# Row maxima over single banks, and bf16 pieces stored once and repeated at the load, in a two-layer attention kernel

## The chip, the core and the metric

The kernel runs on one core of one Trainium2 chip. The core has TensorE (PE, with its weight loads as PEld), VectorE (DVE), ScalarE (ACT), GpSimd (POOL) and SyncE (SP), which issues most DMAs. The metric is the device time of one execution in microseconds.

## The reference

The program is a chain of blocks over x of shape 4 x 1024 x 128: a gated linear recurrence with a feed-forward layer, a mixture of 16 experts, an attention, a second attention with a mixture of 8 experts and two layer norms. The change lies in the two attentions. Each has 16 heads of 8 dimensions, rotary positions and an ordinary softmax:

```python
q = q * cos + _rotate_half(q) * sin
k = k * cos + _rotate_half(k) * sin
scores = jnp.einsum('bhqd,bhkd->bhqk', q, k) / sqrt(HD)
attn = jax.nn.softmax(scores, axis=-1)
ao = jnp.einsum('bhqk,bhkd->bhqd', attn, v)
```

## The kernel before

*Two stages per attention layer.* `attention_inputs` makes Q, K and V for all four batches; `attention` computes scores, softmax and output. All engines meet at a barrier between stages. Inside a stage each engine works through its own list in order, and semaphores tie the lists together.

*Pieces.* A float32 value of Q or K is split into three bf16 pieces (largest, rest, rest of the rest). A product of Q and K is a sum over six pairs of pieces, `TERMS`, so one head needs 6 x 8 = 48 rows of pieces, and three rows more in which Q holds the three pieces of the row's maximum and K holds -1. These 51 rows are the contraction of one matmul, which therefore gives the score less the maximum. `attention_inputs` stores the pieces to a scratch tensor in memory, `qk_parts`, row by row as the 51 rows want them (L803, 6 stores of 256 KB for each batch and each of Q and K, called a pair; the constant rows once, L795). `load_group` (L757) loads four heads, a group, of a batch into `qs` and `ks`, one DMA of 51 rows per head and tensor. There are 16 groups per layer.

*Q/K stage.* For each of 16 jobs per layer (batch, Q or K, half of 1024 positions) TensorE projects, VectorE rotates (L878 to L888), ScalarE rounds to the first piece (L956), GpSimd takes the rest (L926), ScalarE rounds to the second (L962), and VectorE makes the third (`last_piece`, L867, two jobs late). The pieces have buffers for three pairs; ScalarE waits in `first_piece` until the pair that used its buffer is stored. SyncE issues in order: the stores of batches 0 and 1, then the loads of groups 0 to 2, then the stores of batches 2 and 3.

*Attention stage.* A group is worked off in two halves (query positions 0 to 511, then 512 to 1023) of 8 steps each; a step is one tile of 128 keys for the four heads. In each step TensorE computes four score tiles (L1162), ScalarE exponentiates them (L1229), and TensorE weighs V with the step before (L1174) into the output bank. In between TensorE runs fills (L1140), which are the plain scores of a later group with queries on partitions: a unit is 128 queries of one head against 1024 keys, two matmuls into two banks, from which VectorE takes one maximum per row (L1252). Sixteen units make a half. `fill_plan` (L991) sets which fills go with which step: units run `LEAD` = 24 ahead of the scores, two per step, and before the first step these 24 are done alone. When a half's maxima are there, GpSimd splits them into pieces (L1046, L1048), TensorE turns them (`turn_max`, L1144, three steps ahead of the half that needs them), VectorE casts them into a row (L1258), and SyncE copies the row into `qs` (L1072). The fills use a ring of two slots of two banks (`M_BANK`, `NM`); a turn takes a slot too, and so does the output projection of a finished batch (`project`, L1150, added by VectorE at L1264).

*Outputs.* At the end of a half ScalarE copies the output bank (L1219), and SyncE moves numerators and denominators with eight DMAs (`move_out`, L1083, L1085). At the end of a batch (every fourth group) VectorE takes the reciprocal of the denominators (L1243), SyncE spreads it over the rows through memory (L1094, L1096), GpSimd multiplies (L1057), and the output is projected.

SyncE's list in a group is: moves of the previous group's half 0, row of maxima for half 0, moves of half 1, row of maxima for half 1, loads of the group three ahead.

Of the kernel before, what the change touches and what calls it, by code (L numbers as in the profile page):

```python
# [15 lines left out]
P = 128  # L16
NT = L // P
HALF = 512
# [10 lines left out]
TERMS = ((0, 0), (0, 1), (1, 0), (1, 1), (0, 2), (2, 0))  # L29
# [7 lines left out]
KM = GH * KT // P  # L37
EPS = 1e-5
# [712 lines left out]
def wait_for_pair(eng, t, layer, pair):  # L751

    uses = len(range(pair % PAIRS, 2 * B, PAIRS))
    eng.wait_ge(t["pair_stored"][pair % PAIRS], 16 * len(TERMS) * (layer * uses + pair // PAIRS + 1))


def load_group(sp, t, layer, a, g):  # L757

    b, h0, n = g // NG, (g % NG) * GH, g % NKF
    if g % NG == 0:  # L760
        for k in range(2):
            wait_for_pair(sp, t, layer, 2 * b + k)
    for j in range(GH):
        r = slice(KT * (j // KM), KT * (j // KM) + ROWS_QK)
        sp.dma_start(a["qs"][r, n, j % KM, :], t["parts"][b, 0, h0 + j, :, :]).then_inc(t["group_loaded"][n], 16)
        sp.dma_start(a["ks"][r, n, j % KM, :], t["parts"][b, 1, h0 + j, :, :]).then_inc(t["group_loaded"][n], 16)


def wait_for_group(eng, t, layer, g):

    eng.wait_ge(t["group_loaded"][g % NKF], 16 * 2 * GH * (GROUPS // NKF * layer + g // NKF + 1))


def attention_inputs(nc, t, w, layer, a):
# [7 lines left out]
    with stage(nc, "loaded", "row_set", "rows_stored", "mixed", "step", "var_ready", "std_ready", "tile_ready", "turned",  # L782
               "y_copied", "proj_done", "rot_a", "rot_used", "summed", "piece0", "rest", "piece1", "piece2", "v_done", "v_used", "cleared") as \
            (block, loaded, row_set, rows_stored, mixed, step, var_ready, std_ready, tile_ready, turned,
# [3 lines left out]
        def _(sp):  # L788
            sp.dma_start(t["cos"][:, :], a["cos_in"]).then_inc(loaded, 16)
            sp.dma_start(t["sin"][:, :], a["sin_in"]).then_inc(loaded, 16)  # L790
            if layer == 0:
                sp.wait_ge(row_set, 2)
                for b in range(B):
                    for k in range(2):
                        sp.dma_start(t["parts"][b, k, :, len(TERMS) * DH:, :],  # L795
                                     a["pieces"][k][0:HEADS, 0:1, :].to_broadcast([HEADS, PIECES, L]))\
                            .then_inc(rows_stored, 16)
            for b in range(B):
                for k in range(2):
                    pair = 2 * b + k  # L800
                    for i, term in sorted(enumerate(TERMS), key=lambda e: e[1][k]):
                        sp.wait_ge((piece0, piece1, piece2)[term[k]], NH * (pair + 1))
                        sp.dma_start(t["parts"][b, k, :, i * DH:(i + 1) * DH, :],  # L803
                                     a["pieces"][term[k]][:, pair % PAIRS, :]).then_inc(t["pair_stored"][pair % PAIRS], 16)
# [738 lines left out]
```

## Time and profile before

| | us |
|---|---|
| median of 3 runs | 2667.34 |
| the runs | 2661.61 to 2667.9 |
| profiled execution | 2658.51 |
| its span, first to last instruction | 2656.6 |
| VectorE busy | 2008.1 (76%) |
| TensorE busy | 2042.7 (77%) |
| ScalarE busy | 1502.8 (57%) |
| GpSimd busy | 546.6 (21%) |

The shares are means over very different stages, so a stage is read by itself: layer 0's Q/K stage ends at about 789 us and its attention at about 1475, layer 1's at about 1584 and 2271. In a profile row, "idle before <- X" is the time the engine stood still just ahead of the instruction and what ended it. SPq rows are DMA issues; their time is how long SyncE was held by the issue, not how long the data took.

### The profile page before, as it was taken

Reading aid. Unit: us, or ns where it says so; the run is one execution under the profiler, and the core shown is the slowest. Engines: PE = TensorE matmul, PEld = TensorE weight load, DVE = VectorE, ACT = ScalarE, POOL = GpSimd, SP = SyncE. Lnnn points to the kernel's source line nnn. Section 1 sums busy time; section 2 is a strip of 40 time slices with the busy share of each in tenths; the row PEclk is TensorE's granted clock in tenths of the full one; section 3 lists DMA queues with packets and bytes.
Section 4 is the critical chain, followed back from the end, with each engine's and each line's share of the span. In section 5 each row is a group of like instructions: output and inputs, shape, how many; then the busy total and the mean of one; then the engine's idle time right before and its main releaser. Section 6 shows DMA issues by size and latency. Waiting matters only on the chain. (4 is left out here: it accounts for less than half of the span.)

```text
span 2656.6 us, 46242 instructions
## 1 busy us (share of the span) xinstructions
PE 2042.7 (77%) x16904; PEld 965.7 (36%) x16904; DVE 2008.1 (76%) x3432; ACT 1502.8 (57%) x2914; POOL 546.6 (21%) x676
## 2 busy tenths in 40 slices
PE   6889873882439999999999549999999999259920
PEld 5668662772212222222222212222222222259920
DVE  6676666664758999999996659999999995476636
ACT  4434431241115988989889215988989898105510
POOL 2233220475620000000000120000000000006655
PEclk9899885696667999999999768999999999559965
DMA  4000000144340001011000340001100100302211
GB/s 183 0 0 0 0 15 24 46 96 79 114 145 15 25 29 35 23 35 31 23 22 11 103 146 15 31 23 35 31 28 31 34 12 10 108 8 69 68 50 54
DMA packets 93241, 120.14 MB, mean 45 GB/s; under 512 B 22896, under 2 KB 55792, under 8 KB 92784
## 3 DMA queue, kind: packets, MB, share of 16 engines
q1 hardware_dynamic: 84080, 99.11, 11.7%
q0 software_dynamic: 8960, 18.37, 3.2%
q8 instruction: 124, 2.03, 0.3%
q14 instruction: 77, 0.63, 0.1%
HBM read 69.18 MB, written 42.73 MB: 42 GB/s over the span
## 5 line engine op out<-in xcount | busy, mean ns | idle before, releaser
L1252 DVE TENSOR_REDUCE mx<-psum 128x1 f32<-128x1024 f32 x1024 | 1174.6, 1215 | 84.2 <-PE psum L1140 84.1
L1229 ACT ACTIVATE p<-psum 128x512 f32<-128x512 f32 x2048 | 1102.4, 596 | 125.2 <-PE psum L1162 90.1
L1140 PE MATMUL psum<-ks,qs 64*128 64x512 bf16 x2048 | 636.0, 393 | 104.1 <-PEq L84 70.3
L1174 PE MATMUL psum<-p,v_ext 128*32 128x256 f32 x8192 | 656.5, 392 | 42.2 <-ACT p L1229 42.1
L1162 PE MATMUL psum<-qs,ks 64*128 64x512 bf16 x2048 | 630.6, 383 | 1.5 <-ACT p L1229 1.1
L1174 PEld LDWEIGHTS psum<-p,v_ext 128*32 128x32 f32 x8192 | 162.5, 108 | 477.4 <-ACT p L1229 257.6
L1162 PEld LDWEIGHTS psum<-qs,ks 64*128 64x128 bf16 x2048 | 122.8, 94 | 403.8 <-ACT p L1229 367.5
L1046 POOL CAST m_near<-mx 128x16 bf16<-128x16 f32 x128 | 25.1, 196 | 1037.6 <-DVE mx L1252 1033.5
L604 ACT ACTIVATE hid<-psum,stage 128x128 f32<-128x128 f32 x448 | 132.1, 366 | 181.8 <-PE psum L574 181.8
L548 POOL DMA_INDIRECT x_in<-n_rows,token_of x152 | 167.8, 1104 | 249.6 <-POOLq L84 183.3
L1140 PEld LDWEIGHTS psum<-ks,qs 64*128 64x128 bf16 x2048 | 118.9, 94 | 161.0 <-DVE mx L1252 81.8
L644 POOL DMA_INDIRECT back<-answers,slot_of x128 | 133.5, 1043 | 93.3 <-issue 56.2
L627 DVE COPY stage<-ew 128x642 f32 (+1 forms) x152 | 96.2, 633 | 69.2 <-DVE y_out L619 63.4
L574 PE MATMUL psum<-x_t,stage 128*128 128x128 f32 x896 | 138.2, 291 | 9.3 <-DVE x_t L613 6.8
L584 PE MATMUL psum<-stage,hid 128*128 128x128 f32 x896 | 126.9, 278 | 0.6 <-ACT hid L604 0.6
L574 PEld LDWEIGHTS psum<-x_t,stage 128*128 128x128 f32 x896 | 115.0, 196 | 26.2 <-DVE x_t L613 24.6
L258 PE MATMUL psum<-y_high,w_high 128*128 128x512 f32 x256 | 106.2, 415 | 19.4 <-PEq L84 19.4
L584 PEld LDWEIGHTS psum<-stage,hid 128*128 128x128 f32 x896 | 114.1, 195 | 1.0 <-ACT hid L604 1.0
L332 POOL TENSOR_TENSOR gated<-state,qg 128x512 f32<-128x512 f32 x64 | 82.4, 1288 | 145.8 <-DVE qg L312 136.3
L258 PE MATMUL psum<-y_low,w_high 128*128 128x512 f32 x256 | 101.7, 397 | 0.0
L258 PE MATMUL psum<-y_high,w_low 128*128 128x512 f32 x256 | 101.4, 396 | 0.0
L299 DVE SCALAR_TENSOR_TENSOR kv<-psum,cols,v 128x512 f32<-128x512 f32 x64 | 48.0, 749 | 63.8 <-ACT v L284 51.9
(192 smaller groups left out, 2097.2 us busy)
## 6 DMA issues: line engine op xcount, KB each, us to landing
qs<-qk_parts SPq DMA_DIRECT2D x128, 102.0 KB
ks<-qk_parts SPq DMA_DIRECT2D x128, 102.0 KB
qk_parts<-piece__1 SPq DMA_DIRECT2D x48, 256.0 KB, 3.7
qk_parts<-piece__2 SPq DMA_DIRECT2D x48, 256.0 KB, 3.6
answers<-y_out SPq DMA_DIRECT2D x152, 64.0 KB, 1.5
ew<-in_moe SPq DMA_DIRECT2D x1, 5136.0 KB, 18.1
ew<-in_moe SPq DMA_DIRECT2D x1, 4624.0 KB, 14.6
n_rows<-xn SPq DMA_DIRECT2D x8, 512.0 KB, 3.2
```

Source lines behind the costliest of these rows:

```text
L258: last = pe.matmul(psum[:, n % BANKS, :], a[:, m, c * P:(c + 1) * P], t[y][:, h * HALF:(h + 1) * HALF], start=(k == 0), stop=(k == 2))
L548: pool.indirect_dma_start(t["x_in"][:, i % NX, :], None, t["n_rows"], bass.IndirectOffsetOnAxis(ap=t["token_of"][:, i:i + 1], axis=0))\
L574: last = pe.matmul(psum[:, 2 + i % 2, f * P:(f + 1) * P], t["stage"][:, i % NST, W1 + f * P:W1 + (f + 1) * P], t["x_t"][:, i % 2, :], star ...
L584: last = pe.matmul(psum[:, 4 + i % 2, 0:P], t["hid"][:, i % 2, f, :], t["stage"][:, i % NST, W2 + f * P:W2 + (f + 1) * P], start=(f == 0), ...
L604: act.activation(t["hid"][:, i % 2, f, :], psum[:, 2 + i % 2, f * P:(f + 1) * P], func, bias=t["stage"][:, i % NST, B1 + f:B1 + f + 1]).th ...
L627: dve.tensor_copy(t["stage"][:, i % NST, :], t["ew"][:, bass.ds(e, 1), :] .rearrange("p a c -> p (a c)")).then_inc(staged, 1)
L644: pool.indirect_dma_start(t["back"][:, b % 2, i, k, :], None, t["answers"], bass.IndirectOffsetOnAxis(ap=t["slot_of"][:, b * NT + i, k:k + ...
L1140: pe.matmul(psum[:, bank, :], a["qs"][r, g % NKF, j % KM, i * P:(i + 1) * P], a["ks"][r, g % NKF, j % KM, k * HALF:(k + 1) * HALF], start= ...
L1162: pe.matmul(psum[:, S_BANK + n % NS, :], a["ks"][r, g % NKF, j % KM, i * P:(i + 1) * P], a["qs"][r, g % NKF, j % KM, h * HALF:(h + 1) * HA ...
L1174: last = pe.matmul(psum[GR * j:GR * j + VW, O_BANK, q], t["v_ext"][:, b * NT + i, VE * (h0 + j):VE * (h0 + j) + VW], a["p"][:, (GH * s + j ...
L1229: act.activation(a["p"][:, n % NP, :], psum[:, S_BANK + n % NS, :], ACT.Exp, scale=DH ** -0.5)\
L1252: dve.tensor_reduce(a["mx"][:, g % 2, h, j, 0, c:c + 1], psum[:, bank:bank + 2, :].rearrange("p a c -> p (a c)"), AX.X, ALU.max)\
```

## The change

- *Pieces stored once.* `qk_parts` holds each piece once, three stores per pair instead of six. `load_group` repeats them while loading: per head three DMAs for Q (its piece i repeated 3 - i times, an array with a repeated dimension), three for K (pieces 0 to 2 - i, read across) and one for three blank rows, 28 per group instead of 8. The blank row is stored once; the -1 of K comes from the memset that clears `ks`.
- *Last pieces.* In layer 1 `last_piece` runs on GpSimd instead of VectorE.
- *Maxima.* Each of the two matmuls of a unit has a ring slot of one bank, four slots in all, and VectorE reduces 512 columns at a time into `mh`. One more reduction per half merges the pairs into `mx`, after which GpSimd splits them.
- *Plan.* `LEAD` is 26, and the maxima are turned four steps ahead.
- *Moves.* The four denominators of a half go in one DMA, ahead of the four numerators: five instead of eight.

```diff
+    done = t["group_loaded"][n]
     for j in range(GH):
-        r = slice(KT * (j // KM), KT * (j // KM) + ROWS_QK)
-        sp.dma_start(a["qs"][r, n, j % KM, :], t["parts"][b, 0, h0 + j, :, :]).then_inc(t["group_loaded"][n], 16)
-        sp.dma_start(a["ks"][r, n, j % KM, :], t["parts"][b, 1, h0 + j, :, :]).then_inc(t["group_loaded"][n], 16)
+        row = KT * (j // KM)
+        for i in range(PIECES):
+            many = PIECES - i
+            sp.dma_start(a["qs"][row:row + many * DH, n, j % KM, :], t["parts"][b, 0, h0 + j, i, :, :]
+                         .unsqueeze(1).to_broadcast([DH, many, L])).then_inc(done, 16)
+            sp.dma_start(a["ks"][row:row + many * DH, n, j % KM, :], t["parts"][b, 1, h0 + j, 0:many, :, :]
+                         .rearrange("m c l -> c m l")).then_inc(done, 16)
+            row += many * DH
+        sp.dma_start(a["qs"][row:row + PIECES, n, j % KM, :], t["blank"].to_broadcast([PIECES, L])).then_inc(done, 16)
...
-                    for i, term in sorted(enumerate(TERMS), key=lambda e: e[1][k]):
-                        sp.wait_ge((piece0, piece1, piece2)[term[k]], NH * (pair + 1))
-                        sp.dma_start(t["parts"][b, k, :, i * DH:(i + 1) * DH, :],
-                                     a["pieces"][term[k]][:, pair % PAIRS, :]).then_inc(t["pair_stored"][pair % PAIRS], 16)
+                    for i, made in enumerate((piece0, piece1, piece2)):
+                        sp.wait_ge(made, NH * (pair + 1))
+                        sp.dma_start(t["parts"][b, k, :, i, :, :], a["pieces"][i][:, pair % PAIRS, :])\
+                            .then_inc(t["pair_stored"][pair % PAIRS], 16)
...
-                    if n >= LATE:
-                        last_piece(n - LATE)
+                    if layer == 0 and n >= LATE:
+                        last_piece(dve, n - LATE)
...
+                    if layer and n >= LATE:
+                        last_piece(pool, n - LATE)
...
-M_BANK, NM = 3, 2
+M_BANK, NM = 3, 4
...
-LEAD = 24
+LEAD = 26
...
-                plan[STEPS * g + NT * h - 3].append(("turn_max", g, h, 0))
+                plan[STEPS * g + NT * h - 4].append(("turn_max", g, h, 0))
...
+                sp.dma_start(a["den"][r, h, :], a["o_raw"][DH:P:GR, h, :].rearrange("j (a c) -> j a c", a=DH))\
+                    .then_inc(moved[h], 16)
                 for j in range(GH):
                     r = DH * (GH * g0 + j)
-                    sp.dma_start(a["num"][r:r + DH, h * HALF:(h + 1) * HALF],
-                                 a["o_raw"][GR * j:GR * j + DH, h, :]).then_inc(moved[h], 16)
-                    sp.dma_start(a["den"][r:r + DH, h, :], a["o_raw"][GR * j + DH:GR * j + DH + 1, h, :]
-                                 .rearrange("p (a c) -> p a c", a=DH)).then_inc(moved[h], 16)
+                    sp.dma_start(a["num"][r:r + DH, c], a["o_raw"][GR * j:GR * j + DH, h, :]).then_inc(moved[h], 16)
...
                 if kind == "max":
                     i, j = place(u)
-                    h, c = divmod(i, TPH)
-                    dve.tensor_reduce(a["mx"][:, g % 2, h, j, 0, c:c + 1],
-                                      psum[:, bank:bank + 2, :].rearrange("p a c -> p (a c)"), AX.X, ALU.max)\
-                        .then_inc(used, 1)
+                    c = UH * (i // TPH) + TPH * j + i % TPH
+                    dve.tensor_reduce(a["mh"][:, g % 2, c, k:k + 1], psum[:, bank, :], AX.X, ALU.max).then_inc(used, 1)
+                    if (u % UH, k) == (UH - 1, 1):
+                        h = u // UH
+                        dve.wait_ge(used, n + 1)
+                        dve.tensor_reduce(a["mx"][:, g % 2, h, :, 0, :],
+                                          a["mh"][:, g % 2, UH * h:UH * (h + 1), :].rearrange("p (j i) k -> p j i k", j=GH),
+                                          AX.X, ALU.max).then_inc(merged, 1)
```

SyncE's list in an attention stage, before, from the last moves of a half over the row of maxima to the loads of a group (`xn` is the numerators' buffer, `den` the denominators'):

```order
L1083 DMA xn<-o_raw 8x512
L1085 DMA den<-o_raw 8x1x64
L1072 DMA qs<-m_row 3x4x128 x4
L765 DMA qs<-qk_parts 51x1024
L766 DMA ks<-qk_parts 51x1024
```

The same place now, with the seven loads of the group's first head:

```order
L1089 DMA den<-o_raw 32x1x64
L1093 DMA xn<-o_raw 8x512 x4
L1078 DMA qs<-m_row 3x4x128 x4
L769 DMA qs<-qk_parts 24x1x1024
L771 DMA ks<-qk_parts 24x1x1024
L769 DMA qs<-qk_parts 16x1x1024
L771 DMA ks<-qk_parts 16x1x1024
L769 DMA qs<-qk_parts 8x1024
L771 DMA ks<-qk_parts 8x1024
L774 DMA qs<-blank 3x1024
```

Between the row of maxima and the next moves SyncE has 28 issues instead of 8; the denominators go first.

VectorE's list at the end of the first batch, before, around its first reciprocal:

```order
L1258 CAST m_row<-psum 48x128
L1252 TENSOR_REDUCE mx<-psum 128x1 x14
L1243 RECIPROCAL inv<-den 128x64
L1252 TENSOR_REDUCE mx<-psum 128x1 x2
L1258 CAST m_row<-psum 48x128
L1252 TENSOR_REDUCE mx<-psum 128x1 x10
L1264 TENSOR_TENSOR x_all<-psum,x_all 128x512
```

The same place now:

```order
L1266 CAST m_row<-psum 48x128
L1256 TENSOR_REDUCE mh<-psum 128x1 x24
L1260 TENSOR_REDUCE mx<-mh 128x4x4
L1256 TENSOR_REDUCE mh<-psum 128x1 x8
L1248 RECIPROCAL inv<-den 128x64
L1266 CAST m_row<-psum 48x128
L1256 TENSOR_REDUCE mh<-psum 128x1 x24
```

The reciprocal has moved from 14 of 16 maxima behind the cast to directly ahead of the next cast, and the merge stands eight maxima ahead of it.

## Rows read from the trace of the kernel before

**Rows 1.** Windows: us, busy us (instructions) of five engines, clock, DMA share, GB/s.

```profile
1000.00:1100.00 100.00, 94.26 (x985) 24.28 (x983) 94.60 (x88) 89.61 (x167) 5.41 (x21) 1.00 0.11 34
```

**Rows 2.** Groups by form: busy us, mean ns of one, idle before and releaser.

```profile
L1252 DVE TENSOR_REDUCE mx<-psum 128x1 f32<-128x1024 f32 x1024 | 1174.6, 1215 | 84.2 <-PE psum L1140 84.1
```

**Rows 3.** Timeline of VectorE, one ordinary half: start, us, instructions, idle before.

```profile
1022.31 0.27 DVE L1258 CAST m_row<-psum 48x128 bf16<-48x128 f32 x1
1023.08 8.02 DVE L1252 TENSOR_REDUCE mx<-psum 128x1 f32<-128x1024 f32 x7 [0.51 <-PE psum L1140]
1031.60 10.27 DVE L1252 TENSOR_REDUCE mx<-psum 128x1 f32<-128x1024 f32 x9 [0.51 <-PE psum L1140]
1041.80 0.27 DVE L1258 CAST m_row<-psum 48x128 bf16<-48x128 f32 x1
```

**Rows 4.** Timeline of all engines, the first score of two half-steps that follow each other.

```profile
1102.61 0.39 PE L1162 MATMUL psum<-qs,ks 64*128 64x512 bf16 x1
...
1103.72 0.39 PE L1162 MATMUL psum<-qs,ks 64*128 64x512 bf16 x1
```

**Rows 5.** Timeline of VectorE around the end of layer 0's second batch.

```profile
1119.75 0.27 DVE L1258 CAST m_row<-psum 48x128 bf16<-48x128 f32 x1
...
1138.47 0.55 DVE L1243 RECIPROCAL inv<-den 128x64 f32<-128x64 f32 x1 [1.40 <-DMA den<-o_raw]
1138.94 2.29 DVE L1252 TENSOR_REDUCE mx<-psum 128x1 f32<-128x1024 f32 x2
...
1142.35 1.22 DVE L1252 TENSOR_REDUCE mx<-psum 128x1 f32<-128x1024 f32 x1 [0.94 <-PE psum L1140]
...
1184.07 0.27 DVE L1258 CAST m_row<-psum 48x128 bf16<-48x128 f32 x1
```

**Rows 6.** Timeline of SyncE, layer 0's Q/K stage: first load, ninth, next stores.

```profile
740.83 0.44 SPq L765 DMA_DIRECT2D qs<-qk_parts  x1
...
744.54 1.56 SPq L765 DMA_DIRECT2D qs<-qk_parts  x1
...
767.22 21.47 SPq L803 DMA_DIRECT2D qk_parts<-piece__1  x24
```

**Rows 7.** Timelines of ScalarE and VectorE, end of the same stage.

```profile
781.15 0.63 ACT L956 ACTIVATE piece__1<-rot 128x512 bf16<-128x512 f32 x1 [28.40 <-DMA qk_parts<-piece__1]
...
784.69 1.28 DVE L867 TENSOR_TENSOR piece__1<-rest,piece__1 128x512 bf16<-128x512 f32 x2
```

**Rows 8.** Timeline of VectorE: two operations of 512 columns from PSUM.

```profile
745.49 1.28 DVE L895 TENSOR_TENSOR v_ext<-psum,rows 128x512 f32<-128x512 f32 x2
```

**Rows 9.** Timelines of SyncE and VectorE, last move of layer 1 and its reciprocal.

```profile
2259.22 0.63 SPq L1085 DMA_DIRECT2D den<-o_raw  x1
...
2260.91 0.55 DVE L1243 RECIPROCAL inv<-den 128x64 f32<-128x64 f32 x1 [5.31 <-DMA den<-o_raw]
```

**Rows 10.** Instructions by line, DMA issues: ns min/median/max, first and last start.

```profile
L766 SPq DMA_DIRECT2D ks<-qk_parts x128: 278/356/1838, 741.3 to 2120.4; - x128
...
L803 SPq DMA_DIRECT2D qk_parts<-piece__1 x48: 517/604/1192, 678.8 to 788.0; - x48
...
L1072 SPq DMA_DIRECT2D qs<-m_row x256: 697/699/887, 813.5 to 2232.0; - x128
L1083 SPq DMA_DIRECT2D xn<-o_raw x256: 629/635/2187, 848.2 to 2258.5; - x128
...
L1096 SPq DMA_DIRECT2D x<-inverses x16: 579/599/619, 984.2 to 2263.0; - x16
```

**Rows 11.** Page, DMA issues: count, KB each, median us from issue to landing.

```profile
qk_parts<-piece__1 SPq DMA_DIRECT2D x48, 256.0 KB, 3.7
```

**Rows 12.** Groups by form, GpSimd on 512 columns.

```profile
L926 POOL TENSOR_TENSOR rest<-rot,piece__2 128x512 f32<-128x512 f32 x16 | 18.9, 1186 | 81.6 <-ACT piece__2 L956 81.6
```

**Rows 13.** Windows as in rows 1: loads in flight, then stores in flight.

```profile
745.00:767.00 22.00, 8.44 (x31) 4.21 (x29) 11.62 (x18) 3.45 (x6) 3.48 (x3) 0.82 0.20 75
767.00:787.00 20.00, 0.00 (x0) 0.00 (x0) 3.63 (x5) 2.93 (x5) 2.72 (x2) 0.50 0.82 277
```

## Prediction before the run

> **What bounds the kernel now.** I first looked for the stages in which one engine is busy all the time. The two attention stages (about 824 to 1430 and 1620 to 2224 us) are such stages: VectorE and TensorE are both about 94% busy at full granted clock, ScalarE 90% [rows 1]. The groups say what VectorE does there: 1024 maxima over two banks, 1215 ns each, and 84 us of idle time in front of them, all of it put down to the TensorE matmul that fills those banks [rows 2]. The timeline of VectorE decides which engine sets the pace [rows 3]: from one turn's cast to the next is 19.49 us, again and again (some 40 of the 62 intervals are such ordinary halves). The seven maxima in 8.02 us start (8.02 - 1.215)/6 = 1.13 us apart, so 16 of them are 18.1 us; the rest is the cast and two idle pieces of 0.51 us, one behind the cast, one in mid-half. TensorE alone is quicker: half-steps of 1.107 us [rows 4], 17.7 us for the 16 of a half. So VectorE is the bound, with 1 us of idle time per half.
>
> The ends of the first three batches are dearer. Three halves from cast to cast take 64.32 us here [rows 5]; the six such places take 62.6 to 64.7, mean 63.3, against 3 x 19.49. The reciprocal waits 1.40 us for the denominators' DMA, and behind it TensorE, which had stopped too, is late by 0.94 us.
>
> Then the stage that makes Q and K, ahead of each attention. There the DMA queue of SyncE is the bound. It issues 24 loads from 740.83, the last 16 of them at (767.22 - 744.54)/16 = 1.42 us each, and only then the next stores [rows 6]. ScalarE stands still for 28.40 us until 781.15, because the buffer it wants to write is still being stored [rows 7]; in layer 1 the same happens. The stage's end hangs on that release.
>
> **The change, part by part.**
>
> *Maxima.* 32 maxima of 512 columns take the place of 16 of 1024. No row shows this form. Another operation that reads 128x512 from PSUM has two instructions in 1.28 us, each 0.68 long, so the second starts 0.60 after the first [rows 8]; scaling the present 1.13 down by 512 columns gives the same: 0.53 less. I take 0.598 (0.590 to 0.605): 19.13 us per half, 1.0 more than now. The merge starts only when the last maximum is through (0.08 us of overlap lost and about 0.04 for the wake-up) and is itself about 0.10: with 32 elements only the fixed 0.07 of the pitch counts. That is 0.23, an estimate from these rows. The cast is 0.27 [rows 3] and an estimated 0.1 for waiting for itself. Sum 19.72 us if VectorE never waits.
>
> Does it stop waiting? With single banks a turn takes a quarter of the ring, not half of it, and VectorE has two or three filled banks ahead, 1.2 to 1.8 us, when TensorE stops in mid-half for the copy of the output bank, which now costs VectorE the second 0.51. TensorE needs 17.7 us and pauses of about this size, so under 19 us, and stays ahead. The two gaps of 1.02 us go, and fixed costs of 1.0 + 0.23 come: an ordinary half becomes 0.23 us *longer*. With 21 of them a layer, 42 in all: **+9.7 us**. With 0.590 it would be -1, with 0.605 +19.
>
> *Turned four steps ahead, LEAD 26.* The first scores come two units later, and then the stage is one step further ahead, which cancels; behind the last turn there is one step more, without maxima, at 2 x 1.107 = +2.2 us per layer. Nothing waits for the row of maxima now, so the earlier turn frees nothing.
>
> *Five output DMAs for eight.* At the end of each layer the last output moves lie on the path: the reciprocal starts 1.69 us after the last issue began [rows 9]. Three issues of 0.635 and their gaps go: -2.0 us per layer. With the step before: **+0.4 us** in all.
>
> *Loads: 28 DMAs for 8 per group.* This is the part that I cost most carefully, because SyncE issues everything in order. By the order, four of the seven per head have shapes that differ between source and target (24x1x1024, 16x1x1024), three are plain (8x1024, 3x1024). The trace prices issues by form [rows 10]: plain loads from memory 0.28 at least, 0.36 median; the load of the spread inverses, which repeats rows as the new ones do, 0.58 to 0.62; the stores, which split 128 partitions into 16x8, 0.52 at least, 0.60 median. I take 0.60 and 0.35, and 0.045 between two issues: 4 x 0.60 + 3 x 0.35 + 7 x 0.045 = 3.77 us per head, 15.1 per group, a mean of 0.54. Bounds: all at the plain price, 0.335 a piece, 9.4 per group; 0.70 and 0.44, 17.7 per group.
>
> In the Q/K stage three groups then take 45.2 us of issuing; now the release comes 781.15 - 740.83 = 40.3 us after the first load. Afterwards it comes after 45.2, two more issues of 0.65 and one landing of 3.7 [rows 11]: 50.2, **9.9 later**. From the release to the end it is 7.5 now (stores until 767.22 + 21.47 = 788.69); afterwards the last pieces end 4.8 behind the release as now [rows 7] and one store of 0.6 follows: 2.1 saved. Layer 0: +7.8. In layer 1 GpSimd makes the last pieces: six operations of about 1.19 us [rows 12] behind the release instead of VectorE's, 3.1 us more, and the loads start 0.7 earlier (VectorE is spared 0.6 per job ahead of them): +10.2. Together **+18 us**; -16 with the cheap loads, +34 with the dear ones. Half as many stores save nothing by themselves: they are ready long before the queue comes to them. The 28.4 us of ScalarE do not go; they grow.
>
> In attention the same queue serves the batch ends. Counted from a cast: four stores of maxima at 0.70 until 3.3 [rows 10], loads until 18.4, five moves, the last issued at 21.2 and landed 1.63 later, 22.8. The reciprocal stands one half behind the cast, ahead of the next one (the order shows it move there): 19.35. It waits 3.4 us, and every maximum behind it on VectorE with it, then TensorE, whose ring fills; it restarts late by about 0.8, less than the 0.94 of [rows 5]. Three halves: 3 x 19.72, two reciprocals at 0.47, two additions at 0.61, 3.4 and 0.8: 65.5 against 63.3. Six places: **+13.6 us** (-11.6 with cheap loads, +30 with dear ones).
>
> *What I cost at nothing.* The blank row's store and the cleared constants lie under the gathers on GpSimd that start the Q/K stage. The row of maxima of the next group is issued behind the moves: it would land about 28 us after the cast, about when TensorE comes to it, so this cover has hardly 1 us to spare.
>
> Sum: 9.7 + 0.4 + 18 + 13.6 = **+42 us**. The profiled execution took 2658.51 us (span 2656.6 and 1.9 around it), 0.33% under the median of 2667.34; I add the difference to the median: **2709 us**.
>
> **The rivals.**
>
> *The loads are cheap, and the stage gets shorter.* Now 51-row loads move 75 GB/s at a DMA share of 0.20 although their queue is full, while the 128-partition stores reach 277 GB/s at 0.82 [rows 13]: the loads use about a fifth of the engines, and the 1.42 us is their service, not their issue. If the new shapes are spread wider, and issuing costs the plain 0.335, a group takes 9.4 us: 9.7 + 0.4 - 16 - 11.6 = -17.5, **2650 us**, faster. It decides from a mean issue of about 0.42 us downward ((40.3 - 5.0)/84). For it: 102 KB plain loads issue in 0.28 us. Against it: both rows with unequal shapes are above 0.5. The Trainium skill, DMA: Bandwidth & Descriptors, "Why a DMA increments its semaphore by 16 and not by 1", says that a DMA runs on the largest number of engines up to 16 that divides the slowest dimension on both sides: 3 for 51 rows, 8 for the new ones. The share of 0.20 agrees with three of sixteen; by that rule service falls and issue alone is left, which is what this rival needs, at its price.
>
> *Everything cancels.* At a mean of 0.43 us the release is 0.8 later, which the shorter end pays back; the reciprocal waits 0.4: -0.2 + 9.7 + 0.4 - 9.2 = +0.7, **2668 us**. For it: first issues behind a wait are cheaper, 0.52.
>
> *Dearer still.* At 0.63 a group takes 17.7 us: +34 and +30, with the rest +74, **2741 us**, and the row of maxima would begin to be late in every group. For it: moves inside the chip's memory cost 0.63 even when plain [rows 10].
>
> **How the numbers follow.** Measurements of this kernel can tell about 0.3% (8 us). My forecast has 0.53, the cheap loads 0.19, the balance 0.14, the dear loads 0.14. Faster is the first rival and a sliver, 0.20; the same 0.14; slower 0.66. The range runs from just above the first rival's middle to the last, 2652 to 2742.
>
> **What would show it.** The maxima should stand 0.60 us apart in unbroken runs with ordinary halves of 19.6 to 19.9 us. The first load to ScalarE's release should be about 50 us, with the wait of ScalarE near 38; issues of the 24- and 16-row loads about 0.6. At batch ends the reciprocal should wait some 3 us. It is wrong if those issues take under 0.42 on average, or if VectorE still waits for TensorE in every half.

## Result and profile after

The changed kernel takes 2740.6 us (median; 2736.1 to 2743.2) against 2665.7 us for the kernel before: a ratio of 1.028, 95% interval 1.027 to 1.029. It is slower by 75 us. The profiled executions differ by 79.1 us of span (2656.6 and 2735.7), and that is the sum taken apart here.

In the middle of an attention stage little has changed. The window that answers to [rows 1], changed kernel, same columns:

```profile
1000.00:1100.00 100.00, 93.00 (x953) 26.84 (x945) 96.07 (x167) 85.57 (x161) 5.82 (x22) 1.00 0.10 25
```

VectorE is busy for 96% of it, but ScalarE has fallen from 90% to 86%: fewer steps are done in the same 100 us. The groups of the page name a wait that the kernel before did not have (busy us, mean ns | idle before, releaser):

```profile
L1256 DVE TENSOR_REDUCE mh<-psum 128x1 f32<-128x512 f32 x2048 | 1240.6, 679 | 91.3 <-PE psum L1145 81.5
...
L1167 PE MATMUL psum<-qs,ks 64*128 64x512 bf16 x2048 | 624.8, 385 | 32.5 <-DMA qs<-m_row 30.4
```

The first line's 81.5 us behind TensorE look like the 84.1 of [rows 2], but they have moved: before, 40.5 us of them lay in the ordinary halves; now 22.0 do, all of them in the halves that begin a group, and 51.2 lie ahead of the two first casts. The second line is the first score of a half. For 30.4 us in all, at 20 places, TensorE stands before it because the row of maxima has not landed. The timeline of VectorE over two halves, where [rows 3] show one of before:

```profile
845.78 0.27 DVE L1266 CAST m_row<-psum 48x128 bf16<-48x128 f32 x1
846.20 14.44 DVE L1256 TENSOR_REDUCE mh<-psum 128x1 f32<-128x512 f32 x24
860.67 0.19 DVE L1260 TENSOR_REDUCE mx<-mh 128x16 f32<-128x32 f32 x1
860.77 4.86 DVE L1256 TENSOR_REDUCE mh<-psum 128x1 f32<-128x512 f32 x8
865.56 0.27 DVE L1266 CAST m_row<-psum 48x128 bf16<-48x128 f32 x1
865.97 10.85 DVE L1256 TENSOR_REDUCE mh<-psum 128x1 f32<-128x512 f32 x18
876.99 3.68 DVE L1256 TENSOR_REDUCE mh<-psum 128x1 f32<-128x512 f32 x6 [0.17 <-PE psum L1145]
...
885.59 0.27 DVE L1266 CAST m_row<-psum 48x128 bf16<-48x128 f32 x1
```

From 845.78 to 865.56 no idle piece is left: 24 maxima in 14.44 us stand (14.44 - 0.679)/23 = 0.598 us apart, and the half takes 19.78 us, 0.29 more than before. The next half, which begins a group, takes 20.03: it has an idle piece. Where that comes from, SyncE's timeline of the same stretch shows (its DMA issues):

```profile
846.08 2.92 SPq L1078 DMA_DIRECT2D qs<-m_row  x4
849.04 0.72 SPq L769 DMA_DIRECT2D qs<-qk_parts  x1
...
864.66 0.27 SPq L774 DMA_DIRECT2D qs<-blank  x1
864.97 0.57 SPq L1089 DMA_DIRECT2D den<-o_raw  x1
865.58 2.70 SPq L1093 DMA_DIRECT2D xn<-o_raw  x4
868.33 3.04 SPq L1078 DMA_DIRECT2D qs<-m_row  x4
```

and TensorE's, of the wait at its end:

```profile
872.48 0.39 PE L1167 MATMUL psum<-qs,ks 64*128 64x512 bf16 x1 [0.62 <-DMA qs<-m_row]
```

The 28 loads hold SyncE for 15.9 us. The moves stand behind them, and the row that was cast at 865.56 is issued at 868.33. TensorE has it 26.7 us after the *first* cast (845.78) and came for it after 26.1. Behind a batch end the store and the spreading of the inverse come between as well, so the loads begin 2 us later and the wait is longer. At the end of layer 0's second batch, the place of [rows 5], VectorE:

```profile
1160.94 0.55 DVE L1248 RECIPROCAL inv<-den 128x64 f32<-128x64 f32 x1 [4.08 <-DMA xn<-o_raw]
1161.41 0.22 DVE L1266 CAST m_row<-psum 48x128 bf16<-48x128 f32 x1
...
1213.62 3.68 DVE L1256 TENSOR_REDUCE mh<-psum 128x1 f32<-128x512 f32 x6 [1.48 <-PE psum L1145]
```

TensorE:

```profile
1161.75 0.60 PE L1145 MATMUL psum<-ks,qs 64*128 64x512 bf16 x1 [3.93 <-DVEq L1268]
...
1213.16 0.39 PE L1167 MATMUL psum<-qs,ks 64*128 64x512 bf16 x1 [2.40 <-DMA qs<-m_row]
```

Here the reciprocal waits 4.08 us (1.40 in [rows 5]; 4.1 to 4.7 at the six batch ends) and TensorE stops with it. In the windows around that stop (clock is the third number from the end) TensorE comes back at the lower of its two levels, 1.2 GHz:

```profile
1150.00:1157.00 7.00, 6.92 (x73) 1.97 (x69) 6.83 (x13) 6.38 (x13) 0.83 (x4) 1.00 0.21 58
1162.00:1167.00 5.00, 5.00 (x33) 0.87 (x32) 4.51 (x8) 2.17 (x4) 0.00 (x0) 0.50 0.04 9
```

In the Q/K stage ScalarE's wait of [rows 7] has grown from 28.40 to 40.49 us (timeline of ScalarE):

```profile
793.52 0.63 ACT L963 ACTIVATE piece__1<-rot 128x512 bf16<-128x512 f32 x1 [40.49 <-DMA qk_parts<-piece__1]
```

The span splits well at VectorE's casts, since 32 stand in each layer. Times in us from the trace of each kernel that was run; the last column is the mean length of three halves at the six batch ends, and the number in brackets is that of the experiment below:

| kernel | first cast | attention 0, first to last cast | to the next layer's first cast | attention 1 | after the last cast | span | batch end |
|---|---|---|---|---|---|---|---|
| before | 813.1 | 627.9 | 167.1 | 621.2 | 427.2 | 2656.6 | 63.3 |
| changed | 822.4 | 652.2 | 180.6 | 653.1 | 427.4 | 2735.7 | 67.4 |
| e1_old_loads (run 1) | 813.1 | 622.8 | 170.2 | 622.9 | 426.8 | 2655.8 | 61.3 |
| e2_new_loads (run 2) | 821.7 | 728.3 | 177.5 | 727.0 | 426.6 | 2881.1 | 72.6 |
| e3_split (run 3) | 820.2 | 621.9 | 180.4 | 622.2 | 427.9 | 2672.6 | 61.3 |
| e4_turn_six (run 4) | 820.6 | 621.5 | 184.8 | 622.7 | 431.0 | 2680.5 | 61.3 |
| e5_rows48 (run 5) | 798.6 | 622.8 | 153.2 | 623.0 | 426.8 | 2624.4 | 61.4 |
| e6_loads_later (run 6) | 814.9 | 622.0 | 167.6 | 622.8 | 425.8 | 2653.1 | 61.4 |
| e8_split_late (run 7) | 787.5 | 622.2 | 148.3 | 622.8 | 426.7 | 2607.4 | 61.4 |
| e9_five_moves (run 8) | 815.0 | 622.2 | 165.4 | 624.5 | 424.8 | 2651.8 | 62.3 |
| e10_rows48_late (run 9) | 790.5 | 622.1 | 144.0 | 622.6 | 425.4 | 2604.7 | 61.3 |
| e11_vector_last (run 10) | 788.1 | 622.4 | 145.2 | 622.4 | 428.7 | 2606.7 | 61.3 |
| e12_interleaved (run 11) | 786.6 | 622.8 | 144.0 | 622.0 | 427.4 | 2602.7 | 61.4 |
| e13_flat (run 12) | 804.0 | 622.0 | 164.0 | 622.1 | 428.1 | 2640.2 | 61.3 |

The first two lines give the 79.1 us but for rounding: 9.2 + 24.4 ahead of and in the first attention, 13.5 + 31.9 for the second, 0.2 behind.

### The profile page after: what moved, and what is told of

It reads as the page before. It is cut to its first block and busy times, and to the rows that moved or that the text cites. A ratio compares the mean times of both kernels' runs of the same rounds, so it can differ in the third digit from the quotient of the medians.

```text
span 2735.7 us, 47722 instructions
## 1 busy us (share of the span) xinstructions
PE 2085.1 (76%) x16904; PEld 1003.1 (37%) x16904; DVE 2076.5 (76%) x4502; ACT 1501.8 (55%) x2914; POOL 567.4 (21%) x692
## 5 line engine op out<-in xcount | busy, mean ns | idle before, releaser
L1256 DVE TENSOR_REDUCE mh<-psum 128x1 f32<-128x512 f32 x2048 | 1240.6, 679 | 91.3 <-PE psum L1145 81.5
L1145 PE MATMUL psum<-ks,qs 64*128 64x512 bf16 x2048 | 686.3, 397 | 125.3 <-PEq L85 96.7
L1179 PE MATMUL psum<-p,v_ext 128*32 128x256 f32 x8192 | 663.2, 396 | 38.7 <-ACT p L1234 38.5
L1167 PE MATMUL psum<-qs,ks 64*128 64x512 bf16 x2048 | 624.8, 385 | 32.5 <-DMA qs<-m_row 30.4
L1145 PEld LDWEIGHTS psum<-ks,qs 64*128 64x128 bf16 x2048 | 154.8, 94 | 269.0 <-DVE mh L1256 131.1
L549 POOL DMA_INDIRECT x_in<-n_rows,token_of x152 | 167.6, 1103 | 249.7 <-POOLq L85 183.3
```

The costliest lines, as they stand in the source:

```text
L549: pool.indirect_dma_start(t["x_in"][:, i % NX, :], None, t["n_rows"], bass.IndirectOffsetOnAxis(ap=t["token_of"][:, i:i + 1], axis=0))\
L1145: pe.matmul(psum[:, bank, :], a["qs"][r, g % NKF, j % KM, i * P:(i + 1) * P], a["ks"][r, g % NKF, j % KM, k * HALF:(k + 1) * HALF], start= ...
L1167: pe.matmul(psum[:, S_BANK + n % NS, :], a["ks"][r, g % NKF, j % KM, i * P:(i + 1) * P], a["qs"][r, g % NKF, j % KM, h * HALF:(h + 1) * HA ...
L1179: last = pe.matmul(psum[GR * j:GR * j + VW, O_BANK, q], t["v_ext"][:, b * NT + i, VE * (h0 + j):VE * (h0 + j) + VW], a["p"][:, (GH * s + j ...
L1256: dve.tensor_reduce(a["mh"][:, g % 2, c, k:k + 1], psum[:, bank, :], AX.X, ALU.max).then_inc(used, 1)
```

## Experiments

The theory was that SyncE's issue time for 28 loads a group is the loss and that the new maxima cost next to nothing. The rivals were that the turn or the single banks make the row late, or that the transfers do. Each kernel was timed beside the kernel before on the same chip; that one took 2663.5, 2662.9 and 2671.3 us in the three sets of four (runs 1 to 4, 5 to 8 and 9 to 12), so times and ratios of different sets agree to about 0.3% at best.

**1. The old stores and loads in the changed kernel.**

```diff
-        for i in range(PIECES):
-            many = PIECES - i
-            sp.dma_start(a["qs"][row:row + many * DH, n, j % KM, :], t["parts"][b, 0, h0 + j, i, :, :]
...
+        r = slice(KT * (j // KM), KT * (j // KM) + ROWS_QK)
+        sp.dma_start(a["qs"][r, n, j % KM, :], t["parts"][b, 0, h0 + j, :, :]).then_inc(t["group_loaded"][n], 16)
+        sp.dma_start(a["ks"][r, n, j % KM, :], t["parts"][b, 1, h0 + j, :, :]).then_inc(t["group_loaded"][n], 16)
```

> The changed kernel with the stores and loads of the kernel before (six stores a pair, eight 51-row loads a group); maxima, merge, earlier turn and five moves stay. Theory (SP's issue time for 28 loads a group is the loss; VectorE pays only for the merge): the extra of the maxima is 40 ordinary halves x 0.29 us, +12 us, the stage ahead of attention ends as before, and no half is longer than 19.8 us outside the batch ends. Time about 2677 us, between 2665 and 2685. Rival (the row of maxima is late because of the single banks and the turn four steps ahead, whatever SP does): halves of 20.0 to 20.6 us stay, with 21.8 to 24 us after each batch end, and the time is 2700 us or more.

Measured: 2656.7 us, ratio 0.998 (0.997 to 0.999). Nearly every ordinary half is 19.78 us, and no wait for the row of maxima is listed for TensorE. So the loads, with the stores that go with them, cost the whole 75 us and more. The time is below the expected range, because batch ends fell to 61.3 us, 2 below the kernel before: the rest of the change is a small gain, not a loss of 12. The timeline of VectorE at the end of layer 0's second batch shows the first reciprocal without a wait, where [rows 5] have one of 1.40 us:

```profile
1116.32 0.27 DVE L1265 CAST m_row<-psum 48x128 bf16<-48x128 f32 x1
...
1136.09 0.54 DVE L1247 RECIPROCAL inv<-den 128x64 f32<-128x64 f32 x1
1136.55 0.22 DVE L1265 CAST m_row<-psum 48x128 bf16<-48x128 f32 x1
```

**2. The new stores and loads alone in the kernel before.**

```diff
-        r = slice(KT * (j // KM), KT * (j // KM) + ROWS_QK)
-        sp.dma_start(a["qs"][r, n, j % KM, :], t["parts"][b, 0, h0 + j, :, :]).then_inc(t["group_loaded"][n], 16)
...
+        for i in range(PIECES):
+            many = PIECES - i
```

> The kernel before with the stores and loads of the change alone (three stores a pair, 28 loads a group); maxima over 1024 columns, turn three steps ahead and eight moves stay. Theory (loads, moves and row of maxima stand in one queue): eight moves take SP 5.3 us where five take 3.3, so each of some 20 rows is about 2 us later than in the changed kernel, +40 us, and each batch end 2 us dearer, +12 us, less 12 us for the merge that is not there. About 2775 us, between 2740 and 2790, slower than the changed kernel. Rival (parts add up, each for itself): what the loads cost in the changed kernel, added to the kernel before, about 2725 us.

Measured: 2882.2 us, ratio 1.082 (1.080 to 1.084). The parts do not add up, as the theory had it, but the effect is twice what it gave. Waits of TensorE (us in total, times, longest):

```profile
PE psum L1163 <- DMA qs<-m_row: 108.9, 20, 6.7
```

The same 20 rows are late, by 5.4 us on average where the changed kernel has 1.5. Two causes can be counted: eight moves in front of each row for five, some 2 us, which the expectation had; and the turn three steps ahead where the change has four, one step of about 2.2 us, which it left out. The rest follows the stop: behind 6.13 us without a row TensorE's matmuls take 0.60 us for 3.5 us, in which the granted clock is 0.55 on average, next to its lower level of 1.2 GHz (timeline of TensorE),

```profile
925.56 0.60 PE L1163 MATMUL psum<-qs,ks 64*128 64x512 bf16 x1 [6.13 <-DMA qs<-m_row]
...
929.12 0.39 PE L1141 MATMUL psum<-ks,qs 64*128 64x512 bf16 x1
```

and this half takes VectorE 27.04 us from cast to cast, 7.5 more than its neighbours:

```profile
914.79 0.27 DVE L1259 CAST m_row<-psum 48x128 bf16<-48x128 f32 x1
...
941.83 0.27 DVE L1259 CAST m_row<-psum 48x128 bf16<-48x128 f32 x1
```

**3. The same loads, half of them later in SyncE's order.**

```diff
                 store_maxima(g, 0)
...
+                if g and g + 2 < GROUPS:
+                    load_group(sp, t, layer, a, g + 2, range(2, GH))
                 if g:
                     move_out(g - 1, 1)
...
-                    load_group(sp, t, layer, a, g + 3)
+                    load_group(sp, t, layer, a, g + 3, range(2))
```

> The changed kernel; the 28 loads of a group are issued in two portions of 14, the first where all of them stood, the second half a group later, behind the next group's first row of maxima. Same transfers, same issue time, other place in SP's order. Theory (moves and rows wait on SP behind 16 us of loads): no row is late and no reciprocal waits for moves, halves fall to 19.8 us and batch ends to about 64; 26 us of late rows and about 20 us at six batch ends come back. About 2697 us, between 2685 and 2712. Rival (the transfers themselves, or VectorE, set the halves): no change, 2735 to 2745.

Measured: 2674.6 us, ratio 1.004 (1.002 to 1.006). With the same transfers and the same issue time, both attentions return to 622 us, as with the old loads. It is the place of the 15.9 us in one queue that costs in the attention stages, not the transfers. SyncE's timeline:

```profile
847.23 0.72 SPq L769 DMA_DIRECT2D qs<-qk_parts  x1
...
855.25 0.57 SPq L1089 DMA_DIRECT2D den<-o_raw  x1
855.86 2.70 SPq L1093 DMA_DIRECT2D xn<-o_raw  x4
864.04 3.04 SPq L1078 DMA_DIRECT2D qs<-m_row  x4
```

Fourteen loads take 8 us, the moves follow at once, and SyncE waits for the row, which it issues 0.3 us after the start of its cast at 863.74. The expectation was 22 us too high, 16 of them for the reason of the first run: a batch end without a late move costs 61.3, not 64. What is left over the first run, 16.8 us of span, lies in the Q/K stages (820.2 and 180.4 against 813.1 and 170.2).

**4. The turn six steps ahead.**

```diff
-LEAD = 26
+LEAD = 30
...
-                plan[STEPS * g + NT * h - 4].append(("turn_max", g, h, 0))
+                plan[STEPS * g + NT * h - 6].append(("turn_max", g, h, 0))
```

> The changed kernel with the maxima turned six steps ahead instead of four, and 30 units of maxima in hand instead of 26; SP's order unchanged. Theory (the row is issued when SP has come through loads and moves, not when it is cast): nothing comes back, 2738 to 2750 (four more units ahead of each layer's first score, +2.4 us each). Rival (the turn comes too late for the row): 5 us more of lead for each row ends all lateness, and some 26 us come back, about 2715.

Measured: 2682.2 us, ratio 1.008 (1.006 to 1.010): 55 us of span came back where the theory said none. It was right that the row is not issued at its cast: it is cast at 1183.81 here and goes out 7.6 us later, behind loads and moves. SyncE's timeline:

```profile
1171.98 0.71 SPq L769 DMA_DIRECT2D qs<-qk_parts  x1
...
1188.03 0.58 SPq L1089 DMA_DIRECT2D den<-o_raw  x1
1188.65 2.68 SPq L1093 DMA_DIRECT2D xn<-o_raw  x4
1191.38 3.04 SPq L1078 DMA_DIRECT2D qs<-m_row  x4
```

But the loads themselves stand behind the row of the half before, which is also cast two steps sooner. The whole chain of row, loads, moves and row moves forward against the scores, and TensorE's wait for rows falls from 30.4 to 1.6 us. The rival's direction was right, its mechanism and its 26 us were not: with the loads the moves come sooner too, and batch ends fall to 61.3.

**5. Loads of 48 rows.** On the kernel of run 1.

```diff
-        r = slice(KT * (j // KM), KT * (j // KM) + ROWS_QK)
...
+        row, rows = KT * (j // KM), len(TERMS) * DH
+        for to, k, lo, hi in (("qs", 0, 0, rows), ("ks", 1, 0, rows), ("qs", 0, rows, ROWS_QK)):
+            sp.dma_start(a[to][row + lo:row + hi, n, j % KM, :], t["parts"][b, k, h0 + j, lo:hi, :])\
```

> The kernel of the first run (changed maxima and moves, old stores and loads), but each 51-row load becomes one of 48 rows and, for the queries, one of the 3 constant rows: 12 issues a group. Theory (the 51-row loads are slow because few of the 16 DMA engines serve them, share 0.20 in rows 13, and 48 rows are spread over all): no backlog is left behind the issues, ScalarE is released in the Q/K stage some 9 us sooner in each layer. About 2639 us, between 2630 and 2650. Rival (the slow loads come of the 1,024 columns or of the queue, not of the number 51): share and release stay, 2655 to 2670.

Measured: 2626.4 us, ratio 0.987 (0.985 to 0.989), and shorter than expected. The loads are issued from 742.61 to 756.97. The window that answers to the first of [rows 13], while loads alone are issued:

```profile
747.00:757.00 10.00, 6.82 (x27) 3.49 (x25) 9.73 (x16) 3.23 (x6) 3.48 (x3) 1.00 0.68 171
```

The DMA share is 0.68 at 171 GB/s, where the 51-row loads had 0.20 at 75. ScalarE waits 9.46 us in place of 28.40. Its release comes 7.0 us after the issue of the first store behind the loads (763.99 - 757.02), where it took 13.9 (781.15 - 767.22); the expectation had counted the shorter issuing alone. The Trainium skill, DMA: Bandwidth & Descriptors, "Why a DMA increments its semaphore by 16 and not by 1", has a rule that makes 3 engines of 51 rows and 16 of 48. The trace's 0.20 agrees with three of sixteen; its 0.68 needs more than ten engines, but does not show all sixteen.

**6. The loads one batch later.** On the kernel of run 1.

```diff
-                if b == 1:
+                if b == 2:
                     if layer == 0:
                         sp.wait_ge(cleared, 2)
```

> The kernel of the first run, but the three groups of loads in the Q/K stage are issued one batch later, behind the stores of pairs 4 and 5 (the stores that ScalarE waits for then stand ahead of the loads). Theory (ScalarE's wait of 28 us in rows 7 is for a store that stands behind the loads in the queue): ScalarE never waits, the stage ends about 20 us sooner in each layer, since the loads of the first group still need 11 us. About 2617 us, between 2607 and 2630. Rival (stores and loads only change places and the attention stage waits for its first loads and for the last stores instead): 2650 to 2665.

Measured: 2655.8 us, ratio 0.997 (0.996 to 0.999): the rival. ScalarE no longer waits for a store, but the stage ends as late as before. SyncE's timeline:

```profile
755.09 0.44 SPq L765 DMA_DIRECT2D qs<-qk_parts  x1
...
779.97 1.84 SPq L766 DMA_DIRECT2D ks<-qk_parts  x1
781.85 9.55 SPq L803 DMA_DIRECT2D qk_parts<-piece__1  x12
```

The first seven 51-row loads are issued in 0.30 to 0.44 us each, those from the tenth on, behind a backlog, in 1.2 to 1.8 us. SyncE gets through the 24 loads only at 781.8, and the last stores, behind them, end the stage. I had taken the wait away, but not the queue.

**7. Only the first group's loads in the Q/K stage.** On the kernel of run 3.

```diff
-                    for g in range(3):
-                        load_group(sp, t, layer, a, g)
+                    load_group(sp, t, layer, a, 0)
...
+            load_next(1, range(GH))
             for g in range(GROUPS):
...
+                load_next(g + 2, range(2))
...
+                load_next(g + 2, range(2, GH))
```

> The changed kernel with the group loads in two portions of 14, as in the third run, and only the first group's 28 issued in the Q/K stage; the second group's stand at the start of attention, each later group's two groups ahead. Theory (SP's issue time of 48 us for three groups sets the end of the Q/K stage): 32 us of it leave the stage, and about 27 us come back in each layer; halves stay at 19.78. About 2620 us, between 2610 and 2640. Rival (the stage's end is set by the pieces on VectorE, ScalarE and GpSimd, or attention's first row then waits for SP): at most 10 us come back, 2664 or more.

Measured: 2611.7 us, ratio 0.982 (0.980 to 0.984). ScalarE's wait falls from 40.49 to 8.47 us; 32.7 and 32.1 us leave the two ways to the first cast, as much as the issues moved. Attention stays at 622.

**8. Five moves alone in the kernel before.**

```diff
+                sp.dma_start(a["den"][r, h, :], a["o_raw"][DH:P:GR, h, :].rearrange("j (a c) -> j a c", a=DH))\
+                    .then_inc(moved[h], 16)
                 for j in range(GH):
...
-                    sp.dma_start(a["den"][r:r + DH, h, :], a["o_raw"][GR * j + DH:GR * j + DH + 1, h, :]
-                                 .rearrange("p (a c) -> p a c", a=DH)).then_inc(moved[h], 16)
```

> The kernel before with one change: five moves a half (one for four denominators) instead of eight. Theory (in the first run the batch ends fell from 62.6 to 64.7 us to 61.35 because the reciprocal no longer waits 1.4 us and more for its moves): the first half of each batch end falls from 21.2 to 21.7 us to about 20, six places, -8 to -10 us: about 2656. Rival (the batch ends fell because TensorE runs four single banks ahead of VectorE): at most 0.3 us at each place, 2662 to 2666.

Measured: 2655.0 us, ratio 0.998 (0.997 to 0.999). At the batch end of [rows 5] the reciprocal's wait falls from 1.40 to 0.76 us; over six places batch ends fall by 1.0 us on average, 5.7 in all. Run 1 has another 1.0 each. Both theories have a half of it, and the second half (single banks, earlier turn) was not taken apart.

**9. 48-row loads in the order of run 7.** On the kernel of run 5.

```diff
-                    for g in range(3):
-                        load_group(sp, t, layer, a, g)
+                    load_group(sp, t, layer, a, 0)
...
+                load_next(g + 2, range(2))
...
+                load_next(g + 2, range(2, GH))
```

> The 48-row kernel (six stores a pair, 12 issues a group) with the order of the split-and-late kernel: the first group alone in the Q/K stage, later groups two ahead in two portions. Theory (ScalarE's remaining wait of 9.5 us for the store behind the loads is what is left of the loads): 24 issues, 13 us, leave the stage, about 8 us come back in each layer: about 2610 us, between 2602 and 2618, level with the kernel that stores once. Rival (the stage now ends with the six stores a pair, 18 us for 24 of them): 2622 to 2630.

Measured: 2606.6 us, ratio 0.976 (0.974 to 0.978), as expected. The kernel that stores six times and the one that stores once end within 3 us of each other's span once their loads stand in the right place.

**10. The second layer's third pieces on VectorE.** On the kernel of run 7.

```diff
-                    if layer == 0 and n >= LATE:
+                    if n >= LATE:
                         last_piece(dve, n - LATE)
...
-                    if layer and n >= LATE:
-                        last_piece(pool, n - LATE)
```

> The split-and-late kernel with the third pieces of the second layer on VectorE, as in the kernel before, in place of GpSimd. Theory (the 3 us by which the way between the layers is longer in the first run than in the kernel before, 170.2 against 167.1 us, are GpSimd's third pieces): 3 us come back, 2608 to 2610. Rival (VectorE is the bound of that stage and 32 subtractions of 0.6 us come on top): 2615 to 2625.

Measured: 2608.9 us, ratio 0.977 (0.975 to 0.979). The way between the layers falls from 148.3 to 145.2 us, the expected 3.1; the total differs too little from run 7 to tell by time alone.

**11. The first group's loads between the stores.** On the kernel of run 7.

```diff
-                if b == 1:
...
-                    load_group(sp, t, layer, a, 0)
+                    if j in range(GH):
+                        load_group(sp, t, layer, a, 0, range(j, j + 1))
```

> The split-and-late kernel with the first group's 28 issues spread in the Q/K stage: one head's seven behind each of the stores of pairs 3 to 6. Theory (ScalarE's last wait of 8.5 us in that stage is for pair 4's store, which stands behind 16 us of loads): pair 4's store is issued 12 us sooner, the wait goes, 8 us come back in each layer: about 2595 us, between 2588 and 2602. Rival (the stores of pairs 5 to 7 now stand behind loads and end the stage as late): 2607 to 2615.

Measured: 2605.6 us, ratio 0.976 (0.974 to 0.978), between theory and rival. ScalarE's wait is gone, but 1.0 us comes back in the first layer and 4.3 in the second against run 7, not 8. SyncE's timeline has pair 7's stores behind the last head:

```profile
756.89 0.70 SPq L769 DMA_DIRECT2D qs<-qk_parts  x1
...
760.91 2.16 SPq L807 DMA_DIRECT2D qk_parts<-piece__1  x3
```

The last piece is made at 758.4, and the stage ends with those stores.

**12. The same loads without repeated or regrouped rows.**

```diff
-            sp.dma_start(a["qs"][row:row + many * DH, n, j % KM, :], t["parts"][b, 0, h0 + j, i, :, :]
-                         .unsqueeze(1).to_broadcast([DH, many, L])).then_inc(done, 16)
+            sp.dma_start(a["qs"][row:row + many * DH, n, j % KM, :], t["parts"][b, 0, h0 + j, 0:many, :, :]
+                         .rearrange("m c l -> (m c) l")).then_inc(done, 16)
...
-                         .rearrange("m c l -> c m l")).then_inc(done, 16)
+                         .rearrange("m c l -> (m c) l")).then_inc(done, 16)
```

> The changed kernel, but each load reads as many rows as it writes, in plain order, with no row repeated or regrouped; same number of issues, rows written and bytes. This puts the pieces in other rows, so the products are not the reference's. Theory (an issue of 24 or 16 rows takes 0.65 us because of its shape; the 48 plain rows took 0.42 in the fifth run): a group's 28 issues fall from 16 to about 10 us, no row of maxima is late, batch ends fall to 61.4 us, and ScalarE's wait in the Q/K stage falls by about 18 us: about 2645 us, between 2630 and 2665. Rival (the price hangs on rows or bytes): 2730 to 2745.

Measured: 2642.9 us, ratio 0.990 (0.987 to 0.992), 2 us from the middle of the theory. The four large issues of one head, SyncE's timeline of this kernel:

```profile
741.70 0.29 SPq L769 DMA_DIRECT2D qs<-qk_parts  x1
742.03 0.36 SPq L771 DMA_DIRECT2D ks<-qk_parts  x1
742.44 0.35 SPq L769 DMA_DIRECT2D qs<-qk_parts  x1
742.83 0.42 SPq L771 DMA_DIRECT2D ks<-qk_parts  x1
```

and, for the same head of the same stage, of the changed kernel:

```profile
745.24 0.67 SPq L769 DMA_DIRECT2D qs<-qk_parts  x1
745.96 0.66 SPq L771 DMA_DIRECT2D ks<-qk_parts  x1
746.65 0.65 SPq L769 DMA_DIRECT2D qs<-qk_parts  x1
747.35 0.65 SPq L771 DMA_DIRECT2D ks<-qk_parts  x1
```

With the rows and bytes that are written unchanged, these four issues cost 0.29 to 0.42 us in place of 0.65 to 0.67, and a group 10.4 to 12.2 us for 15.8 to 17.1. That is enough for every row and every move to be in time. The price hangs on the shape; the loads of K show it most plainly, as they read the same rows in either kernel and only their order differs.

## Why the prediction came out as it did

The forecast was 42 us slower, 2709 us; it is 75, at the far end of the range, where the rival "dearer still" stood. Its time came true without its condition: issues took 0.57 us on average, not 0.63. That the range held is luck: its far end was priced for dearer issues, and a third of the loss is a term that the sum does not have. In us of span:

| term | forecast | measured |
|---|---|---|
| VectorE's own 0.29 per ordinary half (40 of them) | +9.7 | +11.6 |
| rows of maxima late, 20 halves that begin a group | 0 | +25.6 |
| batch ends, six | +13.6 | +24.8 |
| ways to the first casts (Q/K stages) | +18 | +22.7 |
| first and last halves, tail | +0.4 | -5.6 |
| sum | +41.7 | +79.1 |

Of the 37 us between the two sums the late rows are 25.6 and the batch ends 11.2.

*Maxima.* The forecast 0.598 us is the measured pitch. An undisturbed half is 19.78 us, forecast 19.72, and VectorE waits no more in it. This step was right, though the prediction took 42 such halves for 40. The first half of each layer came out shorter than before, by 4.1 and 1.0 us; no run takes that apart.

*"The row of maxima ... would land about 28 us after the cast, about when TensorE comes to it, so this cover has hardly 1 us to spare."* This is the step that failed. I saw the place, gave it no price, and put lateness "in every group" only on the dearest issues. The row is there after 26.7 us, sooner than I wrote, but TensorE comes after 26.1. The cover was short by 0.6 to 1.6 us in 14 groups, and their halves became 0.3 to 1.5 longer. Behind the six batch ends it was short by 2.4 to 3.6, and the halves became 2.0 to 4.2 longer, because two inverse DMAs and a round trip to memory delay the loads there, a part of the queue that I had not counted for this row. Runs 1, 3 and 12 each take the lateness away in another way, and each takes all of it.

*"Nothing waits for the row of maxima now, so the earlier turn frees nothing."* True of the kernel before; wrong as a judgement of the change, in which the parts lean on each other. With the new loads alone (run 2) attention is 728 us a layer, with earlier turn and five moves 652. Two steps more of lead (run 4) close the gap.

*Batch ends.* The mechanism was right and its size low. The reciprocal waits 4.1 to 4.7 us (forecast 3.4). TensorE's stop of 3.93 us is followed by at least 5 us at 1.2 GHz, where I had allowed 0.8 for a late restart; the second half of each batch end takes 21.6 to 22.8 us, against 20.8 without the stop. And I took the saving by five moves only behind the last group: run 8 shows 5.7 us at the batch ends of the kernel before, which the change does not get: there 15.9 us of loads stand in front of the moves.

*Loads and Q/K stage.* Right in mechanism and a little low in size (18 against 22.7): 28 issues take 15.9 us (forecast 15.1), the release comes 793.52 - 741.15 = 52.4 us after the first load (forecast 50.2), ScalarE waits 40.5 (forecast 38). The 3.1 us for GpSimd's third pieces were found in run 10.

The rival of cheap loads needed 0.42 us per issue. Run 12's flat loads have about that and end below the kernel before, as that rival said; the shapes of the change do not.

## What to carry to other kernels

Price a DMA by its issue, too, and by shape: a load that repeats or regroups rows held its queue twice as long as a plain one of the same rows and bytes. In an in-order queue follow each chain around its loop, here row, loads, moves and row, and compare its end with the moment the consumer comes, in the worst group and not only in the ordinary one; a cover with "1 us to spare" needs a price. Then move the long block before giving up the change: the same 28 loads in two portions and mostly outside the Q/K stage turned 2.8% slower into 1.8% faster (run 7), and spreading the first group's loads between the stores took some 5 us more out of the Q/K stages (run 11).

## What the runs showed of the hardware that was not expected

- Issue time of a load on SyncE: 0.65 to 0.67 us for 24 or 16 rows that are repeated or regrouped, 0.29 to 0.42 for as many plain rows, 0.27 for three rows (run 12 and the changed kernel).
- The issue of a load also grows with what stands in the queue: the same 51-row load took 0.30 to 0.44 us first and 1.2 to 1.8 us behind a backlog (run 6).
- Loads of 51 rows moved 75 GB/s at a DMA share of 0.20, loads of 48 rows 171 GB/s at 0.68 (run 5).
- A stop of TensorE of 3.93 us cost more than its length: the granted clock stood at 1.2 GHz from 1162 to 1167 us, behind it. Behind the stop of 2.40 us at 1213 us it stayed at 2.4 GHz.
